# Attention norms on Trainium2: the guard maxima of the sums of squares move from VectorE to GpSimd

### What is the reference?

```python
def l2norm(t):
    n = jnp.linalg.norm(t, axis=-1, keepdims=True)
    return t / jnp.maximum(n, EPS)            # EPS = 1e-12

def tanh_norm(t):
    n = jnp.linalg.norm(t, axis=-1, keepdims=True)
    return jnp.tanh(n) * (t / jnp.maximum(n, EPS))

queries, keys, values = (l2norm(queries), l2norm(keys), l2norm(values))
sim = jnp.einsum('bhid,bhjd->bhij', queries, keys)
r = 1.0 / (jnp.exp(ls_iaw) + 1.0)[None, :, None, None]
attn = jnp.square(jax.nn.relu(1.0 - r * (1.0 - sim)))
aggr = jnp.einsum('bhij,bhjd->bhid', attn, values)
out = tanh_norm(aggr) * jnp.tanh(jax.nn.silu(gates))
out = out * jnp.exp(ls_hws)[None, :, None, None]
```

### What was edited?

Each maximum with the guard (32 over the chunks' sums, 16 over the aggregates' sums, on 128 x 8 or 128 x 4 fp32) leaves VectorE's program and is done by GpSimd ahead of its power. GpSimd now waits for the sum's semaphore, takes the maximum (for the chunks into `rno`, for the aggregates in place in `ass`), waits for it, and raises in place or into `ari`. The values are the same.

```diff
@@ norm_scale (GpSimd)
+            pool.wait_ge(s_ssq, 4 * s + j + 1)
+            r = rno[:, j, 0:heads]
+            nc.gpsimd.tensor_scalar(r, ssq[:, j, 0:heads], (EPS * WS) ** 2, None, ALU.max).then_inc(s_ssm, 1)
             pool.wait_ge(s_ssm, 4 * s + j + 1)
-            r = rno[:, j, 0:heads]
-            nc.gpsimd.tensor_tensor(r, ssq[:, j, 0:heads], neg_half[:, 0:heads], ALU.pow).then_inc(s_pow, 1)
+            nc.gpsimd.tensor_tensor(r, r, neg_half[:, 0:heads], ALU.pow).then_inc(s_pow, 1)
...
         def aggregate_rsqrt(a, pair):
+            pool.wait_ge(s_ass, 2 * a + pair + 1)
+            sums = ass[:, pair].rearrange("p t e -> p (t e)")
+            nc.gpsimd.tensor_scalar(sums, sums, (EPS * AGS) ** 2, None, ALU.max).then_inc(s_asm, 1)
             pool.wait_ge(s_asm, 2 * a + pair + 1)
-            nc.gpsimd.tensor_tensor(ari[:, pair].rearrange("p t e -> p (t e)"),
-                                    ass[:, pair].rearrange("p t e -> p (t e)"), neg_half[:, 0:2 * TT],
+            nc.gpsimd.tensor_tensor(ari[:, pair].rearrange("p t e -> p (t e)"), sums, neg_half[:, 0:2 * TT],
                                     ALU.pow).then_inc(s_ari, 1)
@@ sum_squares (VectorE)
                                     AXX, ALU.add).then_inc(s_ssq, 1)
-            dve.wait_ge(s_ssq, 4 * s + j + 1)
-            nc.vector.tensor_scalar(ssq[:, j, 0:heads], ssq[:, j, 0:heads], (EPS * WS) ** 2, None,
-                                    ALU.max).then_inc(s_ssm, 1)
@@ aggregate_sums (VectorE)
                                     ALU.add).then_inc(s_ass, 1)
-            dve.wait_ge(s_ass, 2 * a + pair + 1)
-            nc.vector.tensor_scalar(ass[:, pair], ass[:, pair], (EPS * AGS) ** 2, None,
-                                    ALU.max).then_inc(s_asm, 1)
```

### Where does the old version spend its time?

One profiled execution on the slowest core, in us unless ns is written; L12 is line 12 of the kernel. 1 busy time (PEld: TensorE's weight loads), 2 busy tenths in 40 slices (PEclk: granted clock), 3 DMA queues, 4 the chain that ended last, 5 costly groups with the idle time before them and its releaser, 6 DMA issues.

```text
span 454.2 us, 7211 instructions; the slowest of 8 cores (447.5 to 454.2 us)
## 1 busy us (share of the span) xinstructions
PE 401.9 (88%) x2388; PEld 216.6 (48%) x2388; DVE 360.6 (79%) x740; ACT 280.3 (62%) x609; POOL 232.4 (51%) x265
## 2 busy tenths in 40 slices
PE   1999999999899799999996789868988999999782
PEld 1454654545465355554663333322444556656440
DVE  1589799888888877875899879907999687877994
ACT  2575987584686564737272258535768797657551
POOL 9335353544534344445444046423756896557762
PEclk9999999999999999999999999988999999999997
DMA  8960432543605212105001000160000000000001
GB/s 194 309 161 1 104 95 61 149 116 71 160 19 170 61 46 80 27 0 128 1 12 51 9 0 14 52 181 17 2 0 0 2 0 1 3 0 1 24 26 46
DMA packets 15665, 27.18 MB, mean 60 GB/s; under 512 B 2824, under 2 KB 7304, under 8 KB 15500
## 3 DMA queue, kind: packets, MB, share of 16 engines
q1 hardware_dynamic: 15628, 26.72, 21.7%
HBM read 22.50 MB, written 1.05 MB: 52 GB/s over the span
## 4 chain that ended last, share of the span: by engine, by line
PE 42%; DVE 29%; ACT 9%; issue 6%; POOL 5%; DMA 4%; SPq 4%; POOLq 0%; ACTq 0%; DVEq 0%
PE bank L367 13%; PE bank L450 6%; PE bank L342 4%; PE bank L415 3%; PE bank L1832 3%; SPq L1368 3%; DVE r_w L770 3%; PE bank L1447 2%; DVE c_mx L1630 2%; DMA r_out<-in_down_packed 2%; DMA xs<-in_x 2%; PE bank L1845 2%; PE bank L1403 2%; POOL a_rno L717 2%; DVE r_wo L770 1%
## 5 line engine op out<-in xcount | busy, mean ns | idle before, releaser
L367 PE MATMUL bank<-r_w,r_x_parts 128*128 128x512 f16 x504 | 115.9, 379 | 2.2 <-DVE r_w L770 2.2
L717 POOL TENSOR_TENSOR a_rno<-a_ssq,a_neg_half 128x8 f32<-128x8 f32 (+1 forms) x32 | 48.1, 1504 | 67.1 <-DVE a_ssq L796 66.7
L367 PEld LDWEIGHTS bank<-r_w,r_x_parts 128*128 128x128 f16 x504 | 47.4, 98 | 54.8 <-DVE r_w L770 3.2
L1600 POOL TENSOR_TENSOR r_v<-r_scores,r_v 128x512 f16<-128x512 f32 x32 | 39.3, 1232 | 54.7 <-ACT r_scores L1523 54.4
L1630 DVE TENSOR_REDUCE c_mx<-bank 128x1 f32<-128x512 f32 x64 | 42.8, 681 | 11.5 <-PE bank L1403 11.3
L1832 PE MATMUL bank<-r_ctx,r_w 128*128 128x256 f16 x352 | 45.7, 272 | 6.4 <-DVE r_wo L2016 4.9
L450 PE MATMUL bank<-r_wo,r_out_t 128*128 128x512 f16 x192 | 43.8, 379 | 1.5 <-DVE r_out_t L787 1.4
L1523 ACT ACTIVATE r_scores<-bank 128x512 f32<-128x512 f32 x64 | 37.9, 597 | 10.0 <-PE bank L1424 9.7
L1832 PEld LDWEIGHTS bank<-r_ctx,r_w 128*128 128x128 f16 x352 | 32.6, 98 | 23.4 <-issue 11.4
L770 DVE SCALAR_TENSOR_TENSOR r_w<-r_stage,r_w 128x256 f16<-128x256 f32 (+1 forms) x56 | 31.3, 614 | 8.8 <-ACT r_w L553 8.7
L724 POOL TENSOR_TENSOR a_ari<-a_ass,a_neg_half 128x4 f32<-128x4 f32 x16 | 19.4, 1215 | 29.6 <-DVE a_ass L823 29.6
(11 more groups left out here) (179 smaller groups left out, 865.0 us busy)
## 6 DMA issues: line engine op xcount, KB each, us to landing
r_stage<-in_w_qg SPq DMA_DIRECT2D x14, 384.0 KB, 4.2
r_stage<-in_w_kv SPq DMA_DIRECT2D x14, 384.0 KB, 4.7
r_stage<-in_w_o SPq DMA_DIRECT2D x16, 256.0 KB, 2.9
r_stacks<-r_ctx SPq DMA_DIRECT2D x48, 32.0 KB, 1.9
r_stage<-in_gate_up_packed SPq DMA_DIRECT2D x2, 704.0 KB, 8.6
r_wo<-in_down_scales SPq DMA_DIRECT2D x1, 1408.0 KB, 13.0
xs<-in_x SPq DMA_DIRECT2D x2, 512.0 KB, 11.4
r_ctx<-in_ctx SPq DMA_DIRECT2D x4, 256.0 KB, 5.9
```

Of the source, the lines that this page charges most:

```text
L367: ins = nc.tensor.matmul(pp[t][:], xT[a][:, kt, b * T + t * P:b * T + (t + 1) * P], w[k % 2][:, c, kt, kind * 512:(kind + 1) * 512], start ...
L717: nc.gpsimd.tensor_tensor(r, ssq[:, j, 0:heads], neg_half[:, 0:heads], ALU.pow).then_inc(s_pow, 1)
L1600: nc.gpsimd.tensor_tensor(w_lo[:, n % W_RING, :], wgt[:, h % 2, lt, :], w_hi[:, n % W_RING, :], ALU.subtract).then_inc(s_wlo, 1)
```

### What were the times without the change?

| | us |
|---|---|
| kernel before, median of 3 | 457.69 (457.57 to 457.83) |
| profiled execution, its own time | 455.97 |
| span of its slowest core | 454.2 |
| spans of the 8 cores | 447.5 to 454.2 |
| busy in the span: TensorE | 401.9 (88%) |
| VectorE | 360.6 (79%) |
| ScalarE | 280.3 (62%) |
| GpSimd | 232.4 (51%) |
| the chain that ended last: TensorE 42%, VectorE 29%, ScalarE 9%, GpSimd 5% | |

### What was expected?

It took VectorE, with visits to GpSimd, as the bound from 57 to 121 us and TensorE from 180 to 206 us. Gains of 1.3 and 0.4 less 0.4 and 0.2 us led to 456.6 us, between 455.2 and 458.4.

### Faster or slower?

Run time went up by 2.1%.

| | kernel before | changed kernel |
|---|---|---|
| time, us | 457.57, 457.69 and 457.83; in a second call 457.32 and 459.39 | 466.67 and 467.07 |
| ratio to before, 95% interval | | 1.0207 (1.0166 to 1.0249) |
| span of the slowest core, us | 454.2 | 464.9 |
| spans of the 8 cores, us | 447.5 to 454.2 | 451.0 to 464.9 |
| busy: VectorE, us | 360.6 | 352.4 |

The change made the kernel slower by 2.1%, outside the predicted range of 455.2 to 458.4 us. (Left out of the comparison are four of the changed kernel's six executions, 478.0 to 483.0 us, in which cores of one die ran at a mean clock of 0.92, and one of the kernel before, at 471.0 us.)

The account below looks back on a forecast made before the run.

Parts of the forecast that it names:

- The gain on VectorE: Sums whose chain stays on VectorE: 7 between 57 and 121 us gain 1.3 us, two near 241 us gain 0.4.
- The price of GpSimd's maximum: Before the root, GpSimd's maximum takes about 0.20 us, like its small multiplication, replacing 0.17 us on VectorE.
- The number of places that pay: Of 13 sums on the chain between 57 and 121 us, 6 go to GpSimd and lose 0.07 us each, 0.4 in all.
- GpSimd's own queue: At the 6 sums going to GpSimd, the longer queue adds a little, within the 0.07 us lost at each.
- That TensorE, with few idle microseconds, would limit the gain: Between 57 and 121 us TensorE has little idle time and becomes the limit at places: 0.2 us taken off.
- The rival named: GpSimd's maximum costs 0.5 us or more; 8 to 10 waited-for norms come 0.3 to 0.4 us later: about 459 us; slower: 0.13.

### Why was the prediction wrong?

The prediction was of 456.6 us, a gain of 1.1 us, and the kernel took 467 us. The main cause is the place of the maximum. On VectorE it was an operation of 0.17 us in a stream that mostly had other work to do until the root came back. On GpSimd it stands between the sum and the root, in the path that VectorE waits for. With VectorE's maxima gone and GpSimd without them as well, the kernel took 0.9936 (0.9912 to 0.9960) of its time before; with GpSimd's 48 maxima in, on the same chip, 1.0122 (1.0078 to 1.0166). That is 1.9% or 8.5 us for maxima on GpSimd, 0.18 us each, against 2.9 us gained on VectorE. By the prediction's own count GpSimd's maxima would have cost 6 x 0.24 = 1.4 us. With VectorE's maxima kept and GpSimd's added, the kernel took 1.0152 (1.0076 to 1.0228) of its time before. The loss is in the attention: from 30 us to its end, the cores of the changed kernel fell 5.5 to 7.0 us behind the kernel before, and those of the kernel without any maximum between 1.2 us ahead and 1.0 us behind, though these had stretches at 0.81 of TensorE's clock besides.

Point by point:

- **The gain on VectorE (0.19 us each, 9 of them on the chain, 1.7 us) held, as far as it can be told.** It was counted only where the chain (the path of work and waits that ended last) stayed on VectorE. Taking out all maxima, those ahead of a root too, gives by the same count 13 x 0.19 + 0.4 = 2.9 us; the kernel with none was faster by 0.64%, 2.9 us of 457.7. That the two agree to a tenth is luck, as the interval goes from 1.8 to 4.0 us.
- **The price of GpSimd's maximum (0.20 us, from its small multiplication) was the step that failed first.** A maximum took 0.45 us on average: 0.22 to 0.25 us where nothing was in its way, 0.59 to 0.75 us behind the start of a VectorE operation on two SBUF tensors, plus 0.08 us until the power starts. The power got back only 3.3 us of it (67.5 us busy for all 48 before, 64.2 after). The 0.20 was read off an operation that often ran while VectorE waited for it; the same rows of the kernel before had the multiplication at up to 0.66 us beside a running VectorE.
- **The number of places that pay (6, those where the old chain crossed to GpSimd) was the larger miss.** Once the sums leave sooner and the roots come later, other norms get onto the path. VectorE waited for GpSimd 20 times before, 18 of them for norms, and 33 times after, 29 for norms, for 14.4 and then 32.0 us, and GpSimd's share of the chain rose from 5% to 13%. The freed 8.2 us of VectorE became waiting. From a sum's end to the finished scale it took 2.62 us instead of 2.24 for a chunk, and 1.96 instead of 1.53 for an aggregate, on average over the 32 and the 16. A loss of 0.4 us in all (6 norms, 0.07 us each) could not hold it.
- **GpSimd's own queue was put at a few hundredths of a microsecond for a norm, inside the 0.07.** In the first two steps the sums come faster than GpSimd raises them, so each maximum also delays the norms behind it: 2.99 us instead of 2.20. With only these eight maxima back on VectorE the early delay was gone, and the kernel still took 1.0118 (1.0041 to 1.0195). With the 16 of the aggregates back it took 1.0011 (0.9971 to 1.0050). How the groups share the loss stays open: with the aggregates' maxima back VectorE still waited 25.0 us for GpSimd, 10.6 more than in the kernel before, so the time does not follow from the sum of the waits.
- **That TensorE, with few idle microseconds, would limit the gain (0.2 us taken off) was one half of its part.** Without any maximum its share of the chain rose from 42% to 52%, so it may limit what a faster VectorE gives; but a late norm stops TensorE too. Between 43 and 46.7 us its busy time on the slowest core fell from 3.62 to 1.84 us, and on four cores its clock then was at 0.50 for 3.4 us. In another measurement, where no core had that fall, the changed kernel still lost 1.2%, so the clock adds to the loss and is not its source. The fall had cost those four cores 1.6 us at 50 us, of which 1.1 us stayed.
- **The rival named (a maximum of 0.5 us or more, each waited-for norm 0.3 to 0.4 us later) had the mechanism right and the number of norms wrong.** The norms did come 0.38 and 0.43 us later on average. It let 8 to 10 of them pay and so put the time at about 459 us; VectorE waited for 18 norms before and 29 after, and the time was 467 us. Its support was misread as well: it set a root of 1.65 us against a lowest of 1.0 to show what a busy VectorE costs, but the first is over 128 x 8 values and the second over 128 x 4. Unhindered these take 1.64 and 1.01 us, and beside a VectorE operation on two SBUF tensors up to 2.1 and 1.4.

### What carries over to other kernels?

Before an operation moves off a busy engine, ask between which two events it comes to lie. Where the busy engine had other work while the result was under way, the operation was nearly hidden there; ahead of the result on the helper engine it lengthens the round trip, and consumers pay that are not on the present chain. Count all waits on the helper that are short or just avoided (here 11 new ones for norms), and price a small GpSimd operation by its rows beside a VectorE that is busy with two SBUF inputs. The Trainium skill, "GPSIMD Engine Reference", section "4.1 Engine selection", puts elementwise maxima on VectorE and not on GpSimd; for these tiny tiles the rows agree, with 0.17 us there against 0.22 to 0.75 here.

### What did the runs show of the hardware?

- A GpSimd maximum over 128 x 8 or 128 x 4 values that nothing holds up took 0.22 to 0.25 us either way: the number of values hardly mattered, while the power took 1.64 and 1.01 us for the two sizes.
- A GpSimd operation that comes up just behind the start of a VectorE operation with two SBUF inputs does not end before it: the maximum ended about 0.1 us after it. The same operation beside a sum or a copy out of a bank was not held up. So the GpSimd operation that comes up first pays: the maximum took over a part of the wait of 0.37 us that the power over 128 x 4 had paid before (1.38 against 1.01 us).
- The other way round it depends on GpSimd's operation. VectorE's operations on two SBUF tensors that began while a power was running took 0.68 to 0.70 us as always; those that began inside GpSimd's multiplication of the gates (128 x 512) took 1.53 to 1.57 us.
- The kernel before took 457.7, 464.4 and 458.9 us in three measurements, and the same pair of kernels gave 1.0207 in the first and 1.0122 in the third. The traces taken with the two later ones show 0.81 of the full clock in stretches of 3 to 15 us from 21 us on.
